# Attention and feed-forward block: one maximum operation for both heads of a chunk, and the sign of the bias on GpSimd

## The edit

Four things change. The seven ring banks become one PSUM tensor, and one VectorE operation takes the maxima of both heads of a chunk wherever its two banks are neighbours; where they are not (the last bank and the first) there are still two operations, with one signal behind both. Both exponentials of the chunk wait for that signal. In the two normalisations the product of the negated mean and the reciprocal root is formed in two GpSimd operations, a product and a change of sign; the VectorE operation that negated the mean is gone. The assumed durations that the scheduler works with are set anew: the maxima, the copies by engine, the scores and transposes without a fixed part. The preference against the same kind twice in a row (half a rank) is gone, and a change between scores and transposes is charged 55 ns instead.

```diff
+BOTH_HEADS = range(PAIRS)
+TURN, STAY = 55, 0
...
-        steps[("ln0a", x)] = Step(v, 1250, [("add", LAST, g)], 6)
-        steps[("rs0", x)] = Step(pl, 1000, [("ln0a", x)], 0)
+        steps[("ln0a", x)] = Step(v, 950, [("add", LAST, g)], 6)
+        steps[("rs0", x)] = Step(pl, 1300, [("ln0a", x)], 0)
...
+def copy_of(cols):
+    return {"ACT": 60 + 0.8 * cols, "DVE": 65 + 1.04 * cols}
...
+def max_of(it):
+
+    return ("max",) + (it[:4] if it[0] in BOTH_HEADS else it)
...
-                    steps[("S",) + it] = Step(("PE",), 1.676 * m + 60 + 60 * (c == nc - 1), after, 2, both("exp", *it),
+                    steps[("S",) + it] = Step(("PE",), 1.676 * m + 60 * (c == nc - 1), after, 2, both("exp", *it),
                                               "half")
                     last_s = ("S",) + it
                     for h in range(2):
-                        steps[("max",) + it + (h,)] = Step(("DVE",), 70 + 1.04 * m, [("S",) + it], 0)
-                        steps[("exp",) + it + (h,)] = Step(("ACT",), 243 + 0.83 * m, [("max",) + it + (h,)], 0, mode="exp")
+                        if p not in BOTH_HEADS:
+                            steps[("max",) + it + (h,)] = Step(("DVE",), 65 + 1.04 * m, [("S",) + it], 0)
+                        elif h == 0:
+                            steps[("max",) + it] = Step(("DVE",), 65 + 2.08 * m, [("S",) + it], 0)
+                        steps[("exp",) + it + (h,)] = Step(("ACT",), 243 + 0.83 * m, [max_of(it + (h,))], 0, mode="exp")
...
-                steps[("T",) + it] = Step(("PE",), 62 * cols / P + 30, after, 2, both("tcopy", *it), "half")
+                steps[("T",) + it] = Step(("PE",), 62 * cols / P, after, 2, both("tcopy", *it), "half")
                 for h in range(2):
-                    steps[("tcopy",) + it + (h,)] = Step(either, 90 + 0.9 * cols / 2, [("T",) + it], 2)
+                    steps[("tcopy",) + it + (h,)] = Step(either, copy_of(cols / 2), [("T",) + it], 2)
...
-            rank = st.rank
+            lean = LEAN.get(it[0], 0)
+            turns = it[0] in ("S", "T") and it[0] != last_half
...
-                if it[0] == last_ring and it[0] in ("S", "T"):
-                    rank += 0.5
+                if turns:
+                    lean += STAY
             for e in st.engines:
                 start = max(when, free[e])
                 changes = st.mode and st.mode != modes[e]
                 if changes:
                     start += CHANGE[e]
-                key = (start + (HOLD[e] if changes else 0), rank, start)
+                elif turns:
+                    start += TURN
+                key = (start + lean + LEAN.get((it[0], e), 0) + (HOLD[e] if changes else 0), st.rank, start)
...
-        banks = [psum(f"bank{b}", [P, BANK]) for b in range(RING)]
+        ring = psum("ring", [P, RING, BANK])
+        banks = [ring[:, b, :] for b in range(RING)]
...
-                pool.tensor_tensor(nbias[w][:, g, :], nmean[w][:, g, :], rstd[w][:, g, :],
+                pool.tensor_tensor(mean_scaled[w][:, g, :], mv[w][:, g, :, 0], rstd[w][:, g, :],
+                                   ALU.mult).then_inc(bias_step[w], 1)
+                pool.wait_ge(bias_step[w], x + 1)
+                pool.tensor_scalar(nbias[w][:, g, :], mean_scaled[w][:, g, :], -1.0, 1.0, ALU.mult,
                                    ALU.mult).then_inc(rstd_ready[w], 1)
...
-                act.wait_ge(max_ready, count(("max",) + it[1:]))
+                act.wait_ge(max_ready, count(max_of(it[1:])))
...
-                dve.tensor_reduce(negmax[:, g, t, h, c:c + 1], banks[bank_of(use, h)][:, 0:m], AX.X, ALU.max,
-                                  negate=True).then_inc(max_ready, 1)
+                b = bank_of(use, 0)
+                if p in BOTH_HEADS and b + 1 < RING:
+                    ins = dve.tensor_reduce(negmax[:, g, t, :, c], ring[:, b:b + 2, 0:m], AX.X, ALU.max, negate=True)
+                else:
+                    for h in range(2) if p in BOTH_HEADS else (it[5],):
+                        ins = dve.tensor_reduce(negmax[:, g, t, h, c:c + 1], banks[bank_of(use, h)][:, 0:m], AX.X,
+                                                ALU.max, negate=True)
+                ins.then_inc(max_ready, 1)
...
-                dve.tensor_scalar(nmean[w][:, g, :], mv[w][:, g, :, 0], -1.0, None, ALU.mult)
```

More of the change, by code:

```diff
@@ L103 @@
 HOLD = {"PE": 100, "ACT": 0}
+TURN, STAY = 55, 0
+LEAN = {}
 def feed_forward_steps(steps):
@@ L146, in feed_forward_steps @@
         steps[("sum", x)] = Step(v, 420, [("down", x)] + old("ln1b", 2), 0)
-        steps[("ln1a", x)] = Step(v, 1250, [("sum", x)], 5)
-        steps[("rs1", x)] = Step(pl, 1000, [("ln1a", x)], 0)
+        steps[("ln1a", x)] = Step(v, 950, [("sum", x)], 5)
+        steps[("rs1", x)] = Step(pl, 1300, [("ln1a", x)], 0)
         steps[("ln1b", x)] = Step(a, 900, [("rs1", x)], 3)
+def copy_of(cols):
+    return {"ACT": 60 + 0.8 * cols, "DVE": 65 + 1.04 * cols}
 def both(*it):
@@ L178, in first_steps @@
         for h in range(2):
-            steps[("xcopy", s, h)] = Step(either, 560, [("XT", s)], 0)
-            steps[("lcopy", s, h)] = Step(either, 560, [("LAT", s)], 0)
+            steps[("xcopy", s, h)] = Step(either, copy_of(BANK), [("XT", s)], 0)
+            steps[("lcopy", s, h)] = Step(either, copy_of(BANK), [("LAT", s)], 0)
     last = ("add", 1, ORDERS_OF_PAIRS[1][-1])
@@ L211, in attention_steps @@
             for h in range(2):
-                steps[("pcopy", p, w, s, h)] = Step(either, 560, [("P", p, w, s)], 2)
+                steps[("pcopy", p, w, s, h)] = Step(either, copy_of(BANK), [("P", p, w, s)], 2)
             last_p = ("P", p, w, s)
@@ L218, in attention_steps @@
             for h in range(2):
-                steps[("vcopy", p, s, h)] = Step(either, 560, [("V", p, s)], 1)
+                steps[("vcopy", p, s, h)] = Step(either, copy_of(BANK), [("V", p, s)], 1)
         for g in ORDERS_OF_PAIRS[p]:
@@ L235, in attention_steps @@
                     for h in range(2):
-                        steps[("max",) + it + (h,)] = Step(("DVE",), 70 + 1.04 * m, [("S",) + it], 0)
-                        steps[("exp",) + it + (h,)] = Step(("ACT",), 243 + 0.83 * m, [("max",) + it + (h,)], 0, mode="exp")
+                        if p not in BOTH_HEADS:
[3 more added lines that the diff above has]
+                        steps[("exp",) + it + (h,)] = Step(("ACT",), 243 + 0.83 * m, [max_of(it + (h,))], 0, mode="exp")
             exps = [("exp", p, g, t, c, h) for t in range(GT) for c in range(nc) for h in range(2)]
             if nc > 1:
-                steps[("F", p, g)] = Step(("DVE",), 420, [("max",) + e[1:] for e in exps], 1)
+                steps[("F", p, g)] = Step(("DVE",), 420, [max_of(e[1:]) for e in exps], 1)
                 steps[("X", p, g)] = Step(("ACT",), 130, [("F", p, g)], 0, mode="exp")
@@ L283, in lay_out @@
     orders = {e: [] for e in free}
-    ring, last_ring, modes = [], None, {"PE": None, "ACT": "exp"}
+    ring, last_half, modes = [], None, {"PE": None, "ACT": "exp"}
     needs = {it: len(st.after) for it, st in steps.items()}
@@ L313, in lay_out @@
         del ready[it]
-        free[e] = end[it] = start + st.ns
+        free[e] = end[it] = start + (st.ns[e] if len(st.engines) > 1 else st.ns)
         at[it] = e
@@ L320, in lay_out @@
             ring += st.freed_by
-            last_ring = it[0]
+        if it[0] in ("S", "T"):
+            last_half = it[0]
         for r in readers.get(it, []):
@@ L443, in block_kernel @@
         rstd = [sb(f"rstd{w}", [P, NG, GT]) for w in range(2)]
-        nmean = [sb(f"nmean{w}", [P, NG, GT]) for w in range(2)]
+        mean_scaled = [sb(f"mean_scaled{w}", [P, NG, GT]) for w in range(2)]
         neg_half = sb("neg_half", [P, GT])
         neg_magic = sb("neg_magic", [P, 1])
-        banks = [psum(f"bank{b}", [P, BANK]) for b in range(RING)]
+        ring = psum("ring", [P, RING, BANK])
+        banks = [ring[:, b, :] for b in range(RING)]
         y_ps = psum("y_ps", [P, BANK])
@@ L477, in block_kernel @@
         magic_ready = [sem(f"magic_ready{w}") for w in range(3)]
+        bias_step = [sem(f"bias_step{w}") for w in range(2)]
         rstd_ready = [sem(f"rstd_ready{w}") for w in range(2)]
@@ L757, in chunk_max @@
             def chunk_max(it):
-                _, p, g, t, c, h = it
+                p, g, t, c = it[1:5]
                 use = ("S", p, g, t, c)
```

## What the kernel has to compute

```python
# attention, 16 heads of 64, causal
latent = x @ w_kv_down
k, v = split(latent @ w_kv_up)
q = x @ w_q
att = softmax(where(causal, q k^T * 64**-0.5, -inf))
x = layernorm(x + (att @ v) @ w_out)
# feed-forward, 352 hidden; fp4() rounds blocks of 16 to the FP4 grid, for inputs and weights
gate, up = fp4(x) @ fp4(w_gate).T, fp4(x) @ fp4(w_up).T
x = layernorm(x + fp4(silu(gate) * up) @ fp4(w_down).T)
```

## The kernel as it stood

| What | Value |
|---|---|
| Time, median of 3 | 926.63 us (923.58 to 926.86) |
| Profiled execution | 923.16 us, its span 921.3 us |
| TensorE busy | 862.2 us (94%) |
| VectorE busy | 715.5 us (78%) |
| ScalarE busy | 654.8 us (71%) |
| GpSimd busy | 426.8 us (46%) |
| Granted TensorE clock, mean | 0.982 of full speed |
| Chain that ended last | TensorE 79%, VectorE 11%, ScalarE 5% |

### Its profile

One profiled execution on the slowest core, in us unless ns is written; L12 is line 12 of the kernel. 1 busy time (PEld: TensorE's weight loads), 2 busy tenths in 40 slices (PEclk: granted clock), 3 DMA queues, 4 the chain that ended last, 5 costly groups with the idle time before them and its releaser, 6 DMA issues.

```text
span 921.3 us, 25180 instructions
## 1 busy us (share of the span) xinstructions
PE 862.2 (94%) x9993; PEld 540.9 (59%) x9993; DVE 715.5 (78%) x1599; ACT 654.8 (71%) x1846; POOL 426.8 (46%) x704
## 2 busy tenths in 40 slices
PE   7999999999999999999999999999999999998664
PEld 4456566666665576556666575656665655655443
DVE  2887778786897778877788678877878579998974
ACT  2878677786797777867677668866778578885542
POOL 0463545543364634573344534663354436547312
PEclk9999999999999999999999999999999999999977
DMA  3000000000000000000000000000000000000000
GB/s 86 10 2 2 5 4 8 1 2 7 7 3 1 7 2 7 3 6 3 8 2 1 7 8 2 1 5 5 7 2 2 2 4 2 1 2 12 12 7 17
DMA packets 10115, 6.46 MB, mean 7 GB/s; under 512 B 784, under 2 KB 10000, under 8 KB 10000
## 3 DMA queue, kind: packets, MB, share of 16 engines
q1 hardware_dynamic: 10000, 4.85, 1.8%
HBM read 3.75 MB, written 1.05 MB: 5 GB/s over the span
## 4 chain that ended last, share of the span: by engine, by line
PE 79%; DVE 11%; ACT 5%; issue 2%; POOL 2%; DMA 1%; SPq 0%; ACTq 0%; POOLq 0%; DVEq 0%
PE bank L945 24%; PE y_ps L988 24%; PE bank L970 15%; PE bank L915 6%; ACT probs L679 4%; DVE negmax L762 4%; PE bank L1002 3%; PE bank L927 3%; DVE turned L755 1%; PE bank L1083 1%; POOL probs L614 1%; DVE ffn L822 1%; PE bank L1065 1%; DMA resid<-in_L_attn_x_dram 1%; DVE amax L805 1%
## 5 line engine op out<-in xcount | busy, mean ns | idle before, releaser
L614 POOL TENSOR_SCALAR probs<-probs,scales 128x512 f32<-128x512 f32 (+3 forms) x640 | 390.5, 636 | 411.9 <-DVE scales L791 371.1
L679 ACT ACTIVATE probs<-bank,negmax 128x512 f32<-128x512 f32 (+3 forms) x640 | 393.2, 628 | 29.2 <-DVE negmax L762 24.6
L762 DVE TENSOR_REDUCE negmax<-bank 128x1 f32<-128x512 f32 (+3 forms) x640 | 353.1, 603 | 31.2 <-PE bank L945 28.4
L945 PE MATMUL bank<-kT,qT 64*128 64x512 f32 (+3 forms) x1280 | 304.6, 560 | 10.9 <-ACT probs L679 6.9
L988 PE MATMUL y_ps<-turned,v 128*64 128x256 f32 (+1 forms) x2304 | 267.8, 372 | 1.6 <-ACT turned L653 0.9
L755 DVE COPY turned<-bank 128x512 f32<-128x512 f32 (+1 forms) x289 | 185.1, 656 | 77.1 <-PE bank L970 76.2
L653 ACT COPY turned<-bank 128x512 f32<-128x512 f32 (+1 forms) x287 | 157.8, 566 | 118.9 <-PE bank L970 117.7
L970 PEld LDWEIGHTS bank<-ident,probs 64*128 64x128 f32 x4352 | 166.3, 139 | 104.9 <-issue 95.3
L988 PEld LDWEIGHTS y_ps<-turned,v 128*64 128x64 f32 x2304 | 155.7, 136 | 101.1 <-issue 39.3
L970 PE MATMUL bank<-ident,probs 64*128 64x64 f32 x4352 | 188.5, 226 | 7.6 <-issue 4.1
L679 ACT ACTIVATION_READ_ACCUMULATOR probs<-bank,negmax 128x1 f32 x640 | 133.0, 208 | 0.0
(11 more groups left out here) (93 smaller groups left out, 507.6 us busy)
## 6 DMA issues: line engine op xcount, KB each, us to landing
resid<-in_L_attn_x_dram SPq DMA_DIRECT2D x2, 512.0 KB, 4.5
out_dram<-ffn SPq DMA_DIRECT2D x8, 128.0 KB, 1.8
w_qp<-in_L_attn_w_q_dram SPq DMA_DIRECT2D x8, 64.0 KB, 2.0
w_kp<-in_L_attn_w_kv_up_dram SPq DMA_DIRECT2D x8, 64.0 KB, 2.1
w_vp<-in_L_attn_w_kv_up_dram SPq DMA_DIRECT2D x8, 64.0 KB, 2.0
w_op<-in_L_attn_w_out_dram SPq DMA_DIRECT2D x8, 64.0 KB, 1.8
ffn<-in_L_ffn_w_down_dram SPq DMA_DIRECT2D x1, 176.0 KB, 2.9
ffn<-in_L_ffn_w_gate_dram SPq DMA_DIRECT2D x1, 128.0 KB, 3.3
```

What stands on the lines that cost most here:

```text
L614: pool.tensor_scalar(row, row, scales[:, g, t, h, c:c + 1], 1.0, ALU.mult, ALU.mult).then_inc(rows_scaled, 1)
L679: act.activation(probs_of[g][:, t, h, a:a + m], banks[bank_of(use, h)][:, 0:m], ACT.Exp, bias=negmax[:, g, t, h, c:c + 1], scale=1.0, accu ...
L762: dve.tensor_reduce(negmax[:, g, t, h, c:c + 1], banks[bank_of(use, h)][:, 0:m], AX.X, ALU.max, negate=True).then_inc(max_ready, 1)
L945: ins = pe.matmul(into[h][:, 0:m], qT[rows, i * P:(i + 1) * P], kT[rows, a:a + m], start=True, stop=not end)
```

## Expected

The prediction took TensorE to bound the kernel from 40 to 760 us, with VectorE pressing harder from 760 to 860 us. It summed 926.6 - 2 - 3 - 5 + 3 to about 920 us, range 910 to 930.

## On the chip

Change in run time: +2.2%.

The changed kernel took 944.9 us (median of 4, 944.81 to 948.3) against 925.11 us for the kernel before (median of 4, 923.55 to 926.86): a ratio of 1.022, interval 1.0198 to 1.0241. It is slower by about 20 us; 920 us was forecast, in a range of 910 to 930.

A forecast was written before the change was run, and what follows sets the result against it.

The forecast's parts named there:

- What bounds the kernel: TensorE bounds 40 to 760 us, busy 118.32 of 120 us; from 760 to 860 us VectorE presses harder, 93.75 of 100 us.
- 18 us had been reckoned: Joining two maxima into one operation removes about 274 starts of 65 ns, 18 us of VectorE, nearly all worth nothing.
- The hold: A chunk's first exponential waits for both maxima, half of 1.21 us longer, holding both banks of the ring: 3 us lost.
- The new order: The 55 ns charge saves an estimated 100 changes between scores and transposes at about 50 ns: 5 us of TensorE's time.
- the way to a slower kernel: Longer score runs outrun exponentials, TensorE stalls on banks, 1 us more a pair, turns not saved: 932 us; slower 0.17.
- The saved starts of maxima in the last pair: In the last pair, where VectorE presses harder, some 34 starts of 65 ns saved can count: 2 us.
- the sign operation taken off VectorE: Sixteen sign operations, priced from one of 0.78 us on the chain, move from VectorE to GpSimd: 3 us on the path.

## Afterwards

### Why the prediction was wrong

The main cause: TensorE, which bounds the attention part, was made to wait, mostly for PSUM banks that exponentials still held, and either of two parts of the change brings such waits by itself. The scheduler's new rule for scores and transposes, put alone into the kernel before, took 947.3 us; the joint maxima alone, with the order found anew for them, took 940.6 us, against 924 us for the kernel before in both cases. The change without these two took 925.6 us, a ratio of 1.0015 with an interval of 0.9999 to 1.0032. In the changed kernel, up to the last product with the values, TensorE is busy 6.5 us less and idle 22.2 us more (52.4 against 30.2 us). Its scores and transposes wait 22.3 us for exponentials (16.8 + 5.5), where the kernel before shows 6.9 us; another 14.3 us of idle time before transposes, 4.1 us in the kernel before, show no releaser. Between 40 and 760 us, in the attention part, it is idle 13.5 us in the kernel before, 31.1 us in the changed one, 25.7 us with the rule alone, 19.6 us with the joint maxima alone and 11.2 us without both. This is not the whole of each loss: with the rule alone 11.5 of 23.3 us lie behind the last product, where the new list leaves more feed-forward work.

- What bounds the kernel: the reading that TensorE sets the pace of attention was right, and the 22 us that VectorE saved (maxima 330.8 instead of 353.1 us; 18 us had been reckoned) brought nothing there.
- The hold, "I take 3 us": this term failed. That the first exponential waits for both maxima and keeps banks of a ring of seven was seen, but weighed far too low. With the joint operation alone in the unchanged order the kernel took 951.6 us, 27 us more; with the order found anew 940.6 us, 16.5 us more. With the operation joined in the unchanged order the exponentials' waits for maxima rose from 21.5 to 73.4 us between 40 and 760 us of the trace, and TensorE's idle time there from 13.5 to 28.5 us.
- The new order, "5 us of TensorE's time" saved, from 100 changes between scores and transposes at 50 ns each: up to the last product TensorE is busy 6.5 us less, and 3.7 us less with the rule alone (with 10 of some 9800 matmuls fewer in the stretch). That 5 us comes near this is luck, as both factors were off: the list makes 418 changes fewer (95 instead of 513), and 6.5 us over them are 16 ns each. What failed is that this was taken as the net effect. Runs of scores fill six of the seven banks at once and then leave ScalarE to work them off; runs of transposes leave ScalarE and VectorE with copies only. That the price of it, TensorE stalled on banks, stood outside the sum was an error of the prediction: it named it only as the way to a slower kernel, at 1 us a pair with 932 us as its end. TensorE's added idle time is 22.2 us over eight pairs, 2.8 us a pair.
- The prediction added the cost of the hold and the saving of the order as independent terms. They are not: in the new order, splitting the maxima again gives 942.75 us, only 2 us less than the changed kernel, while in the old order joining them costs 27 us. The trace suggests why, though this is argued and not shown: behind three chunks in a row the exponentials queue in any case, so that only the first of them gains from an early maximum.
- The saved starts of maxima in the last pair, "2 us", and the sign operation taken off VectorE, "3 us on the path": not seen in the time. With the sign on GpSimd and the other new durations but separate maxima and the old rule the time is that of the kernel before. The 0.78 us from which the sign operation was priced is one of sixteen, whose median is 171 ns. In the changed kernel the sixteen are gone (5.9 us of VectorE before), but the addition next to them rose from 3.1 to 4.3 us, and GpSimd's part of the normalisations grew from 16.3 to 21.0 us, all of it between one VectorE step and the ScalarE step that waits for it.

The Trainium skill, page "Perfetto Trace Analysis", section "Optimizing Scalar/DVE Operations", says that grouping into larger operations can improve throughput if the engine is saturated, and that where Scalar or Vector are not saturated but cause bubbles on other engines, "breaking up instructions may allow work to be completed sooner." The runs agree with the second half: VectorE was busy 78% of the span and not saturated, and joining its operations cost 16.5 to 27 us without the new rule. In no run here was VectorE saturated over the span, which is the case of the first half.

What stays open: the two halves of the new rule, the dropped preference and the charge of 55 ns, were not tried apart. The changed kernel's feed-forward end, behind the last product, is 6.1 us longer at a granted clock of 0.67 instead of 0.76; whether its order of work or the lower clock makes it longer was not tried; that the same 157 matmuls keep TensorE busy 4.6 us longer (37.60 instead of 32.99) speaks for the clock, but does not show it. With the joint maxima alone and the order found anew, TensorE's busy time up to the last product also rose, from 829.2 to 836.8 us, beside 13.1 us more of idle time. Twenty matmuls more lie in that stretch (9858 instead of 9838), and TensorE is busy 2.6 us less behind it; what lengthened the busy part by the other 5 us was not found.

### What to carry to other kernels

An operation that serves two consumers is ready for the first of them only when it is done for the last. On an engine with slack, joining saves time that nobody waits for, and the longer wait goes to whoever holds a buffer meanwhile: read how long the shared buffer is held before and after, not how busy the engine is. And where one engine bounds the work and three others feed it through a small ring, alternating its kinds of work can be what keeps the feeders busy: what is saved in its own switching (3.7 us with the new rule alone) can be lost several times over in its idle time (15.4 us more).

### What the runs showed of the hardware

A reduction over two neighbouring PSUM banks costs what its columns cost: as a group of its own, the joint maximum over 2 x 256 columns took 687 ns on average and the one over 2 x 512 took 1219 ns, where a single one over 512 columns of one bank took 683 ns. Crossing into the second bank shows no price of its own. The lines, the single one from the kernel before and the two joint ones from the changed kernel:

```profile
L762 DVE TENSOR_REDUCE negmax<-bank 128x1 f32<-128x512 f32 x448 | 285.4, 683 | 30.6 <-PE bank L945 28.4 <-PE bank L953 1.0
...
L791 DVE TENSOR_REDUCE negmax<-ring 128x2 f32<-128x1024 f32 x194 | 230.4, 1219 | 29.4 <-PE ring L977 21.2 <-PE ring L985 6.6
...
L791 DVE TENSOR_REDUCE negmax<-ring 128x2 f32<-128x512 f32 x27 | 18.5, 687 | 18.2 <-PE ring L985 17.7
```

In the places read, transposes gained nothing from running in a row: 120 of them took 3.89 us up to the next scores (576.57 to 580.46), 0.52 us for 16, while 16 between two chunks of scores took 0.50 us in the kernel before (567.59 to 568.09). Scores in a row showed a small gain: three chunks took 2.77 us up to the products (570.40 to 573.17), while in the kernel before a single one took 1.04 us up to products (568.09 to 569.13) and 0.93 us up to transposes (566.66 to 567.59). If the last of the three took 1.04 us as well, the two ahead of it took some 0.87 us each.
